# Two GpSimd additions moved to the head of the iteration, in layers 0 and 1 of a four-layer kernel

**Trace summary.** How to read it: one execution, slowest core, us unless ns; L and a number is a source line. 1 busy time by engine, 2 the same in 40 slices (tenths; PEclk the granted TensorE clock), 3 DMA queues, 4 the chain that set the end, 5 groups by cost and what they waited for, 6 DMA issues and landing times. The chain is left out here.

```text
span 1385.1 us, 18985 instructions
## 1 busy us (share of the span) xinstructions
PE 1202.6 (87%) x6034; PEld 928.1 (67%) x6034; DVE 979.5 (71%) x1885; ACT 628.3 (45%) x1136; POOL 326.5 (24%) x282
## 2 busy tenths in 40 slices
PE   0989999999999999878369889999974999999995
PEld 0656767676767576646137778888873787788873
DVE  6778696969696777443595965555544689999885
ACT  2124444343525344433174445555552566665552
POOL 3120413232131403030304343333312111111000
PEclk9999999999999999968658999999997999999997
DMA  4321222121212020200203201111015122222100
GB/s 134 122 62 61 61 77 61 55 82 46 79 59 76 22 70 17 76 16 0 88 0 123 92 31 61 62 61 58 4 24 136 51 57 76 79 83 83 35 16 31
DMA packets 55592, 84.08 MB, mean 61 GB/s; under 512 B 13004, under 2 KB 45788, under 8 KB 51188
## 3 DMA queue, kind: packets, MB, share of 16 engines
q1 hardware_dynamic: 48608, 75.12, 17.2%
q10 hardware_dynamic: 6932, 8.30, 1.8%
HBM read 74.75 MB, written 8.65 MB: 60 GB/s over the span
## 5 line engine op out<-in xcount | busy, mean ns | idle before, releaser
L1462 DVE TENSOR_TENSOR hid_lo<-hid,hid_hi 128x512 fp32r<-128x512 f32 x128 | 94.4, 742 | 99.1 <-ACT hid_hi L1373 98.8
L1372 ACT ACTIVATE hid<-bank 128x512 f32<-128x512 f32 x128 | 76.5, 597 | 129.7 <-PE bank L1298 129.7
L1315 PE MATMUL bank<-w2hi,hid_hi 128*128 128x256 f32 x512 | 130.0, 286 | 4.3 <-ACT hid_hi L1373 4.3
L1957 PE MATMUL bank<-hc_part,taps 128*128 128x512 f32 x504 | 132.5, 407 | 0.0
L1315 PE MATMUL bank<-w2lo,hid_hi 128*128 128x256 f32 x512 | 128.5, 284 | 0.0
L413 ACT ACTIVATE hid<-bank 128x512 f32<-128x512 f32 x64 | 38.2, 596 | 189.8 <-PE bank L747 186.6
L747 PE MATMUL bank<-hg_part,wproj 128*128 128x512 f32 x384 | 114.5, 433 | 8.2 <-DVE hg_part L586 4.3
L1957 PEld LDWEIGHTS bank<-hc_part,taps 128*128 128x128 f32 x504 | 93.6, 191 | 23.3 <-issue 3.2
L1315 PEld LDWEIGHTS bank<-w2hi,hid_hi 128*128 128x128 f32 x512 | 98.0, 191 | 15.3 <-ACT hid_hi L1373 7.6
L747 PE MATMUL bank<-du_part,wfc 128*128 128x512 f32 x384 | 105.8, 417 | 0.3 <-DVE mean_r L603 0.3
L747 PE MATMUL bank<-xa_part,w 128*128 128x512 f32 x384 | 100.9, 402 | 4.5 <-DVE xa_part L723 4.2
(11 more groups left out here) (262 smaller groups left out, 2661.5 us busy)
## 6 DMA issues: line engine op xcount, KB each, us to landing
w1raw<-in_L_ffn_w SPq DMA_DIRECT2D x8, 1024.0 KB, 5.8
w2raw<-in_L_ffn_w SPq DMA_DIRECT2D x8, 1024.0 KB, 4.7
w1e<-in_L_ffn_w SPq DMA_DIRECT2D x8, 1024.0 KB, 4.9
w2e<-in_L_ffn_w SPq DMA_DIRECT2D x8, 1024.0 KB, 4.8
places_b<-places SPq DMA_DIRECT2D x32, 256.0 KB, 4.7
xc<-in_xp SPq DMA_DIRECT2D x32, 129.0 KB, 2.2
xu<-in_xp SPq DMA_DIRECT2D x32, 128.0 KB, 2.3
xd<-in_xp SPq DMA_DIRECT2D x32, 128.0 KB, 2.2
```

The source lines that it names most:

```text
L1315: nc.tensor.matmul(sums_of(place, i), hid_hi[:, g % 2, i * P:(i + 1) * P], wpart[:, c, :], start=c == 0 and i % 2 == 0 and wpart is w2hi, ...
L1372: nc.scalar.activation(hid[:, g % 2, :], bank[g % 2][:], ACT.Gelu_apprx_tanh)
L1462: nc.vector.tensor_tensor(hid_lo[:, g % 2, :], hid[:, g % 2, :], hid_hi[:, g % 2, :].bitcast(F32), ALU.subtract).then_inc(lo_ready, 1)
L1957: return nc.tensor.matmul(out, lhsT, rhs, start=start, stop=stop)
```

**Old kernel.**

| what | value |
|---|---|
| time, median of 3 | 1390.16 us (1388.4 to 1391.16) |
| the profiled execution | 1386.95 us, span 1385.1 us |
| busy over the span | PE 87%, PEld 67%, DVE 71%, ACT 45%, POOL 24% |
| granted TensorE clock, mean | 0.938 |
| L369, first addition (POOL), 60 to 560 us | 6 times, mean 2386 ns |
| L370, second addition (POOL), 60 to 560 us | 6 times, mean 2342 ns |
| L676 rdiag (DVE), ns min/median/max | 692/2862/2884, 8 times |
| L552 topf cast (DVE), ns min/median/max | 171/655/656, 8 times |
| L586 hg cast (DVE), ns min/median/max | 426/427/1404, 64 times |
| L354, power for the gates (POOL), mean | 1023 ns |
| z from issue to landing, median | 2.5 us |

**Task.**

```python
yp_x = pad(y, last axis, 'reflect');  lap_x = yp_x[:, :, :-2] - 2.0 * y + yp_x[:, :, 2:]
yp_y = pad(y, token axis, 'reflect'); lap_y = yp_y[:, :-2, :] - 2.0 * y + yp_y[:, 2:, :]
du_dt = zX * lap_x + zY * lap_y + zR * y * (1.0 - y)      # diffusion and reaction
x = x + moe0(du_dt)                    # 8 experts, top-2 gates by softmax
x = x + ffn1(x @ W[subject] + b)       # layernorm, attn_w, one expert, next_w
# layer 2: low-rank adapter and experts; layer 3: adapter, quantized product, convolution
```

**Modification.** GpSimd's two additions for pair n+1 stood behind the power for the layernorm (L365), between it and the splits of xn. They now stand directly behind the power for the gates (L354), ahead of the splits of y, with the same wait on x_in. VectorE's, ScalarE's, TensorE's and SyncE's programs are the same.

```diff
                     pool.wait_ge(dm_ready, n + 1)
                     nc.gpsimd.tensor_tensor(small[:, 1, :], euler[:, 0:TILES], small[:, 0, :], ALU.pow).then_inc(ex_ready, 1)
+                    if not is_last(n):
+                        pool.wait_ge(x_in, X_IN * n + 2 * X_IN)
+                        nc.gpsimd.tensor_tensor(xu[:], xu[:], xd[:], ALU.add).then_inc(sums, 1)
+                        nc.gpsimd.tensor_tensor(tsum[:], xc[:, :, :, 0:S], xc[:, :, :, 2:S + 2], ALU.add).then_inc(sums, 1)
                 if j is not None:
 
                     for o in range(KD):
...
                 if j is not None:
                     pool.wait_ge(var_ready, j + 1)
                     nc.gpsimd.tensor_tensor(rstd[:], var[:], neghalf[:], ALU.pow).then_inc(rstd_ready, 1)
-                if n is not None and not is_last(n):
-
-                    pool.wait_ge(x_in, X_IN * n + 2 * X_IN)
-                    nc.gpsimd.tensor_tensor(xu[:], xu[:], xd[:], ALU.add).then_inc(sums, 1)
-                    nc.gpsimd.tensor_tensor(tsum[:], xc[:, :, :, 0:S], xc[:, :, :, 2:S + 2], ALU.add).then_inc(sums, 1)
                 if j is not None:
 
                     for o in range(KD):
```

**After the run.** New time over old: 1.0103, so slower.

The changed kernel takes 1403.65 us (median of 4 runs, 1398.93 to 1407.30) against 1389.28 us (4 runs, 1387.67 to 1391.16). The ratio is 1.0103, 95% interval 1.0072 to 1.0134, so it is slower by 10 to 19 us. The profiled execution took 1401.86 us, its span is 1400.1 us (before: 1385.1).

What follows compares the result with a forecast made beforehand. TensorE was taken as fullest in layers 0 and 1, with little slack through short steps on other engines. Net 4.3 - 2 = 2.3 us in five pairs, 11.5; pair 1 loses 1, pair 0 gains 1: +11, 1400 us, range 1387 to 1408.

Steps and rivals of the forecast that it cites:

- Small instructions are held as well: VectorE's gating chain at the new place: GpSimd holds even short instructions, a 128x8 cast taking 0.66 us against 0.17 undisturbed.
- A loss of 4.3 us: New place, five pairs with all three stages: x2 comes late for TensorE, losing 2.5 to 4.5 us, say 4.3.
- About 2 us a pair: Old place: VectorE's rdiag and the hg conversion are no longer held, giving back about 2 us on TensorE's path.
- Pair 1 loses 1, pair 0 gains 1: Pair 1 loses about 1 us more, as its last transfer delays the y splits; pair 0 gains about 1 us.

Runs made afterwards that it cites:

- ordered start: ScalarE issues layer 0's two large weight loads only once the first pair's inputs landed, in both kernels: changed 1401.96 us, before 1389.31 us.

**Why the prediction was right.**

**The main cause.** VectorE stands still while GpSimd adds. Moved to the head of the iteration, the additions lie over VectorE's short chain that computes the gates, and that chain is followed on VectorE by the additions for x2 (the stream behind layer 1, tile sq), on which TensorE's next product waits. The kernel before took 1389.3 us, the changed one 1403.7. With the additions cut to one column, at the new place and behind the same wait for the inputs, the kernel took 1370.9 us. With them in full size and at the same place in GpSimd's order, but held back until x2 was done, it took 1375.8 us. So neither the wait for the inputs nor GpSimd's time is what costs, but what VectorE has to do under the additions: x2 came 10.5 us behind the gate power instead of 4.9, and TensorE stood still for up to 3.58 us, which it had not done before.

**"Small instructions are held as well": right.** The prediction read off one short cast that VectorE's smallest instructions wait for GpSimd too, and the sign of the forecast hung on it. Two operations of 128x32 elements took 4.19 us instead of 0.29. The y splits held the rest of the chain again, as forecast, and x2 was ready 10.5 us behind the gate power, instead of 4.9. The prediction had x2 at 231 to 233 us in the iteration of the kernel before whose gate power starts at 221.6 us; carried over to it, 10.5 us is 232.1. The Trainium skill, SBUF — State Buffer, "Who interferes with whom", says that a VectorE instruction with two SBUF inputs, or in a two-port mode, and a GpSimd instruction that reads SBUF exclude each other for the whole of the one that came first. The additions and splits here agree with it (0.29 us became 4.19); GpSimd's powers, with both inputs in SBUF, do not (the 5.43 us one is shown at the end).

**"A loss of 4.3 us" in each of five pairs: too small, 5.05 measured** (gate power to softmax power, mean 17.02 us against 11.97; in the traces with the ordered start 5.63). The prediction took the whole loss for waiting on x2, and had no term for the clock. In the runs the waiting is less than 4.3 and the clock adds to it. TensorE waited 3.1 us for x2 on the mean (15.5 us in five pairs, 3.58 us at most). Ahead of the standstill TensorE's granted clock was 1.00, behind it 0.56 over 3.6 us, most of it at the lower level of 1.2 GHz, and the product there took 3.47 us instead of 1.88. With filler products in the standstill the clock stayed at 1.00, the product took 1.93 us, the stretch had a mean of 15.28 us, and the kernel took 1392.1 us: by that 3.3 us of the loss are lateness and 1.7 us clock. The Trainium skill, TensorE: Matmul & The Clock Gate, "What's actually happening", names the two levels, 1.2 GHz for an idle array and 2.4 GHz for a busy one; the trace agrees (0.50 over 4 us behind another of these standstills).

**"About 2 us a pair" given back at the old place: too small, 2.65 measured** in each of pairs 1 to 6 (layernorm power to xn splits, 8.78 us before, 6.13 changed, on the mean). The prediction had named both holds that go away: rdiag's (2.86 us instead of 0.69) and that on the cast of hg behind it (1.40 instead of 0.43), 3.1 us together on VectorE. It counted 2 of them without saying why. In pair 3, VectorE's scaling of the layernorm, which the xn splits wait for, came 6.58 us behind the layernorm power before and 3.93 us in the changed kernel; the rest of the 3.1 us is taken up by a wait of 0.41 us for TensorE.

**Pair 1 loses 1, pair 0 gains 1: both missed.** In pair 1 the y splits are delayed by the last transfer, as forecast, but the size varies. In the first two traces the delay (2.39 us up to the layernorm power) and the gain (2.65) cancel, and pair 1 is 0.2 us shorter. In the traces with the ordered start, where the last transfer is issued as late as in the kernel before, the delay is 4.89 us and pair 1 is 2.3 us longer. Pair 0 was the same, 39.79 against 39.70 us. It could gain nothing: pair 0 has no step between the power for the gates and the additions, so the move changes nothing in GpSimd's order there (the additions began 4.86 us behind the gate power before, 4.84 changed).

**The sum.** Forecast +11 us (its terms add up to 11.5, and 1400 is 10 above the 1390 that the prediction started from; nothing hangs on either). In the first two traces the terms are 5 x 5.05 + 2.39 - 6 x 2.65 = +11.7 us. The stretches between softmax and layernorm power happened to be 2.3 us longer in the kernel before, and smaller such differences take off another 0.6, which leaves +8.8 for pairs 1 to 6. Those 2.3 us are the clock's too: the longest stretch, 12.27 us, ran at a granted clock of 0.72, and one of 10.07 us at 1.00. In the two traces with the ordered start pairs 1 to 6 differ by +15.8 us. Of the 14.4 us between the medians, the start may have a part that has nothing to do with the change: in the traced runs of five kernels with the same code up to there, the first gate power came at 37.48, 42.35, 41.88, 40.15 and 37.30 us, as the first inputs landed between 12 and 17 us. With the start ordered in both kernels the means of ten runs each differ by 12.1 us, plus or minus 2.7. So the place, the way and the chain of waits were foreseen; that +11 comes so near to 12.1 is in part luck: the loss and the gain were both set too low, and the two errors go opposite ways. How much of the 14.4 us is chance stays open.

**What to carry to other kernels.**

An idle gap on GpSimd is no free place: ask what VectorE runs in it, and how short its instructions are and who waits for them. Moving GpSimd's two additions a little further, to where VectorE itself waits for TensorE, turned 1.0% slower into 0.9% faster (1375.8 us). When a stall on TensorE is priced, add the slower clock behind it: here a standstill of 3.6 us made the next product 1.6 us longer. And compare means of many runs: the same code behind the change took 864.6 to 871.1 us in seven traces.

**What the runs showed that I had not expected.**

Not every GpSimd instruction holds VectorE. During the softmax power, 5.43 us long and with inputs in SBUF, VectorE ran a product of two SBUF operands (L652, 1.28 us for two, as in pair 1, which has no softmax power) and a cast (L586, 0.43 us, its shortest anywhere) at full pace. Why a power does not hold it and an addition does, no run here shows. Kernel before:

```profile
233.56 5.43 POOL L362 TENSOR_TENSOR pe_<-euler,sc 128x32 f32<-128x32 f32 x1 [2.06 <-DVE sc L638]
...
234.83 0.43 DVE L586 CAST hg_part<-hid 128x512 fp32r<-128x512 f32 x1
...
237.10 1.28 DVE L652 TENSOR_TENSOR sq<-cen 128x512 f32<-128x512 f32 x2
```

Between two additions that follow each other directly, VectorE got about one instruction in. In pair 5 of the changed kernel the two operations of L564 got past after the first addition (2.49 us), and the next one, L567, was held by the second (1.82 us instead of 0.19); in all, the hold was as long (4.35 us against 4.41 in pair 3):

```profile
382.97 2.49 DVE L564 TENSOR_TENSOR pick<-pick,small 128x32 f32<-128x32 f32 x2
383.03 2.38 POOL L357 TENSOR_TENSOR xu<-xu,xd 128x1024 f32<-128x1024 f32 x1 [0.71 <-DMA z<-in_cond]
385.37 1.89 POOL L358 TENSOR_TENSOR tsum<-xc 128x1024 f32<-128x1024 f32 x1
385.50 1.82 DVE L567 TENSOR_TENSOR gates<-pick 128x32 f32<-128x32 f32 x1
```
